# A post-layernorm transformer layer on eight cores: ScalarE's copy of the x2 transposes placed before its wait for the variance

### What is the reference?

```python
def _layernorm(x, axis=-1, eps=1e-5):
    m = jnp.mean(x, axis=axis, keepdims=True)
    v = jnp.var(x, axis=axis, keepdims=True)
    return (x - m) / jnp.sqrt(v + eps)

def attn(x, Wq, Wk, Wv, Wo):                       # attention over features, not positions
    q, k, v = x @ Wq, x @ Wk, x @ Wv
    scores = einsum('bes,bfs->bef', qT, kT) / sqrt(64)
    out = einsum('bef,bfs->bes', softmax(scores), vT)
    return swapaxes(out, 1, 2) @ Wo

def ffn(x, w1, b1, w2, b2):                        # D_MODEL 2048, D_FF 8192
    # absmean_quant: sign(w) where |w| >= 0.7 * mean(|w|), else 0
    h = gelu(x @ absmean_quant(w1).T + b1)
    return h @ absmean_quant(w2).T + b2

# L0_attn_x: (8, 2048, 2048) f32
x = _layernorm(x + attn(x, ...))                   # called x2 in the kernel
x = _layernorm(x + ffn(x, ...))
```

### What was edited?

In ScalarE's loop over the sixteen tiles the call of `x2T_out(m - 2)`, which waits for the transposes of tile m-2 and copies them from PSUM, is moved from behind the activation that writes x2b of tile m to the head of the iteration, in front of the wait for the variance of tile m. Nothing else differs.

```diff
             for m in range(nE):
                 p = m % 2
+                if m >= 2:
+                    x2T_out(m - 2)
                 s.wait_ge(v_var, m + 1)
                 if m >= 2:
                     s.wait_ge(v_rs, m - 1)
@@
                 s.activation(x2b[:, p * 2048:p * 2048 + 2048], zbuf[:, p * 2048:p * 2048 + 2048], AF.Identity,
                              bias=mr[:, p:p + 1], scale=rstd[:, p:p + 1]).then_inc(a_xb, 1)
-                if m >= 2:
-                    x2T_out(m - 2)
                 s.wait_ge(v_x2, m + 1)
```

### Where does the old version spend its time?

The page is one execution under the profiler, slowest core; times in us unless marked ns, Lnnn a source line. Parts: engine busy times, 40 slices in busy tenths (PEclk is TensorE's granted clock), DMA queues, the critical chain, the costliest instruction groups (busy, mean ns, idle before and its releaser), DMA issues.

```text
span 3246.8 us, 35669 instructions; the slowest of 8 cores (3234.0 to 3246.8 us)
## 1 busy us (share of the span) xinstructions
PE 3039.8 (94%) x14045; PEld 1396.5 (43%) x14330; DVE 1241.2 (38%) x1230; ACT 584.2 (18%) x789; POOL 0.2 (0%) x4
## 2 busy tenths in 40 slices
PE   5999899999999866659999999999999999999998
PEld 2544344444444333324444444444444444444443
DVE  3200033311222543345555546555333334633336
ACT  0145422365022111112111111111100000000000
POOL 0000000000000000000000000000000000000000
PEclk9999999999999988889999999999999999999999
DMA  9556556798255633336777998877442424742322
GB/s 281 167 162 189 190 186 233 247 317 266 81 190 188 202 125 135 117 116 223 230 232 231 288 276 268 236 228 229 144 185 78 156 78 161 267 156 78 152 81 117
DMA packets 145750, 607.49 MB, mean 187 GB/s; under 512 B 16304, under 2 KB 16432, under 8 KB 135216
## 3 DMA queue, kind: packets, MB, share of 16 engines
q1 hardware_dynamic: 112896, 503.37, 48.7%
q10 hardware_dynamic: 32688, 101.82, 8.4%
HBM read 504.46 MB, written 100.66 MB: 186 GB/s over the span
## 4 chain that ended last, share of the span: by engine, by line
PE 91%; DVE 3%; issue 2%; DMA 2%; ACT 1%; DVEq 0%; ACTq 0%; SPq 0%
PE ps L478 27%; PE ps L501 26%; PE ps L449 7%; PE ps L371 7%; PE ps L414 7%; PE ps L393 7%; PE ps L345 6%; PE ps L297 3%; DMA fring<-x_tm 2%; PE ps L428 1%; ACT x2T L777 1%; DVE zbuf L639 1%; DVE oacc L717 0%; DVE bst L689 0%; DMA fring<-wq_t 0%
## 5 line engine op out<-in xcount | busy, mean ns | idle before, releaser
L478 PE MATMUL ps<-x2T,w1q 128*128 128x512 bf16 x4013 | 880.3, 380 | 4.5 <-issue 0.2
L501 PE MATMUL ps<-w2g,hg 128*128 128x512 bf16 x4014 | 879.9, 379 | 4.3
L478 PEld LDWEIGHTS ps<-x2T,w1q 128*128 128x128 bf16 x4096 | 400.1, 98 | 484.1 <-issue 0.8
L501 PEld LDWEIGHTS ps<-w2g,hg 128*128 128x128 bf16 x4096 | 400.0, 98 | 484.0
L717 DVE TENSOR_TENSOR oacc<-ps,oacc 128x2048 f32<-128x2048 f32 x128 | 293.2, 2291 | 542.7 <-PE ps L501 516.6
L531 DVE TENSOR_SCALAR msk<-fring,thr 128x1024 bf16<-128x1024 f32 x250 | 178.8, 750 | 393.6 <-DMA w2q_h<-w2q 193.2
L748 ACT ACTIVATE fring<-fring 128x1024 f32<-128x1024 f32 x256 | 269.4, 1054 | 296.0 <-DMA fring<-w2t 253.1
L819 ACT ACTIVATE hst<-ps,b1sb 128x1024 bf16<-128x1024 f32 x128 | 142.5, 1113 | 733.1 <-PE ps L478 727.3
L449 PE MATMUL ps<-m,lring 128*128 128x512 bf16 x1000 | 237.7, 399 | 2.3 <-issue 1.3
L345 PE MATMUL ps<-wkb,gmat 128*128 128x512 bf16 x1002 | 226.0, 384 | 9.9 <-DVE gmat L554 7.7
L371 PE MATMUL ps<-tmat,lring 128*128 128x512 bf16 x1004 | 220.1, 379 | 1.0
(11 more groups left out here) (58 smaller groups left out, 794.9 us busy)
## 6 DMA issues: line engine op xcount, KB each, us to landing
fring<-w_t SPq DMA_DIRECT2D x256, 512.0 KB, 5.9
fring<-w2t SPq DMA_DIRECT2D x256, 512.0 KB, 6.7
w2g<-w2q_h SPq DMA_DIRECT2D x16, 4096.0 KB, 14.7
fring<-x_tm SPq DMA_DIRECT2D x64, 512.0 KB, 6.5
h_h<-hst ACTq DMA_DIRECT2D x128, 256.0 KB, 4.2
w2q_h<-w2q ACTq DMA_DIRECT2D x64, 512.0 KB, 4.6
hg<-h_h SPq DMA_DIRECT2D x16, 2048.0 KB, 19.3
fring<-wk SPq DMA_DIRECT2D x32, 512.0 KB, 7.4
```

What stands on the lines that cost most here:

```text
L478: mm = t.matmul(bank(b + c), w1q[:, (f % NW1Q) * 2048 + k * P:(f % NW1Q) * 2048 + k * P + P], x2T[:, hs * 16384 + k * HALF + c * 512:hs * ...
L501: mm = t.matmul(bank(st + c), hg[:, k * HALF + j * P:k * HALF + j * P + P], wg[:, k * E + c * 512:k * E + c * 512 + 512], start=(k == 0), ...
```

### What were the times without the change?

| what | before |
|---|---|
| time, median of 3 runs | 3249.92 us (3249.5 to 3251.11) |
| the profiled execution: its own time | 3248.38 us |
| its span (slowest core; all cores 3234.0 to 3246.8) | 3246.8 us |
| granted TensorE clock, mean of the slowest core | 0.975 |
| PE busy | 3039.8 us (94%) |
| DVE busy | 1241.2 us (38%) |
| ACT busy | 584.2 us (18%) |

### What did the forecast say?

The prediction took TensorE's waits for ScalarE's copy in the x2 stage to lie on the path that sets the end. It summed 3249.9 - 134.3 - 35 + 5 = 3086 us, with a range of 3076 to 3112 us.

### Did it help?

The edit saved 5.0% of the run time.

The changed kernel is faster: the ratio of its time to that of before is 0.9497, with a 95% interval of 0.9474 to 0.952. Its times are 3085.02 and 3087.20 us, against a median of 3249.71 us before (3248.14 to 3251.11); two further executions, in which one die was held at a lower granted clock, are left out. The difference is about 164 us, 5.0%.

A forecast was written before the change was run, and what follows sets the result against it.

The forecast's parts named there:

- All of the wait would go: In the x2 stage, TensorE's idle time before each tile's transposes, waiting for ScalarE's copy, would vanish: 134.3 us over fourteen tiles.
- The clock would give back 35 us: In the x2 stage, without gaps a tile's transposes and matmuls take 14.8 instead of 17.3 us: 35 us over fourteen tiles.
- 5 us were kept back for new waits: An allowance of 5 us, added to the forecast time for new short waits, as VectorE and transfers fit with little room.
- The doubt about VectorE and the transfers: At a period of about 15 us, VectorE's 12 us a tile and transfers of about 210 GB/s fit, with little room.
- Nothing would be lost behind the stage: The 134.3 us of waiting in the x2 stage lie wholly on the path that sets the kernel's end.
- The strongest way to no gain: In the x2 stage, TensorE waits for the ring's loads instead: time stays near 3250 us; chance of within 0.2%: 0.02.

### Why was the prediction right?

The main cause of the measured gain: ScalarE's copy of the transposes of tile m-2 now ends while TensorE still runs the matmuls of tile m. Before, it began only when VectorE and ScalarE had worked through tile m, and TensorE sat idle for 8.88 us in a usual tile. Its wait for the copy fell from 134.3 us to 0.5 us. Nearly all the rest of the 164.6 us, about 28 us, came from the clock, which no longer fell in the gaps.

**All of the wait would go.** The forecast took away the 134.3 us; 133.8 us went. The reasoning was that the inputs of the copy and of the transposes had been ready since the tile before, so that only ScalarE's order held them up. Putting the copy between the square root and x2b left a gap of 5.61 us and a gain of only 1.7%, and leaving the call in its old place but letting it copy tile m-1 gave the whole gain (ratio 0.9487). So the time at which the copy ends decides, and not its place as such.

**The clock would give back 35 us.** It gave back about 28 us, so the mechanism was right and the size too high. The profile has 30.8 us less of TensorE's time outside the wait; 2.2 us of this are the last 0.17 us of each tile's matmuls, which overlap with the transposes behind them where no gap stands between. The forecast took the 17.3 us of one tile's transposes and matmuls against 14.8 us; 14.7 us came after the change. But by the starts of their rows the fourteen tiles behind a gap took 16.1 to 17.8 us besides the wait, 16.9 us on average, so the tile chosen had lost more than most; and the matmuls behind the last gap belong to the next stage and lost only 0.65 us. That the clock is a cause of its own was shown by filling the gaps with 38 matmuls whose results nobody used, with the copy as late as before: the kernel was 0.7% faster (ratio 0.993, 0.9912 to 0.9948) and the stage 23.8 us shorter. In the windows of the kernel before, one tile shows it directly (length, busy of each engine, then PEclk, DMA share, GB/s):

```profile
1235.40:1244.00 8.60, 0.00 (x0) 0.01 (x1) 7.77 (x10) 4.14 (x3) 0.00 (x0) 0.69 0.58 183
1244.00:1249.00 5.00, 4.76 (x23) 2.86 (x25) 0.00 (x0) 0.00 (x0) 0.00 (x0) 0.50 0.51 210
1249.00:1253.00 4.00, 4.00 (x20) 1.84 (x19) 0.00 (x0) 0.00 (x0) 0.00 (x0) 1.00 0.00 0
```

The granted clock falls during the idle stretch. The transposes and the first matmuls run at 0.50, which is 1.2 GHz, and then 1.00, 2.4 GHz, is granted again. The Trainium skill, "TensorE: Matmul & The Clock Gate", Part 1, says that the clock has these two levels, the lower one after idleness, and gives start-to-start times of 55.6 and 215.7 ns for matmuls of 128 and 512 columns at the higher one; the trace agrees, with 13.81 us for 64 matmuls (215.8 ns each) and 0.89 us for 16 transposes (55.6 ns each) in the chain of waits after the change.

**5 us were kept back for new waits.** Only 0.5 us appeared, one wait for the copy, in the first tile in which VectorE also quantizes w1, which delays the f32 tile that ScalarE stores before it copies. The doubt about VectorE and the transfers was hardly needed. VectorE has 10.2 us of work in a usual tile's 14.7 us, where the forecast said about 12, and the transfers reached 221 GB/s over the stage without TensorE ever waiting for its rows. The forecast was -134.3 - 35 + 5 = -164.3 us, and -133.8 - 30.8 = -164.6 us came. That the sums agree so closely is in part luck: the 35 us were 4.2 us more than the 30.8 us that came outside the wait, the reserve was 4.5 us more than the 0.5 us of new wait, and the two have opposite signs.

**Nothing would be lost behind the stage.** The work after it took 1783.7 us before and 1783.6 us after. The strongest way to no gain that the forecast named, loads that cannot follow the shorter period, did not show.

### What carries over to other kernels?

When an engine runs in the order of its program, ask of each instruction that frees a buffer which newer work stands ahead of it. A copy whose input has long been ready should not stand behind a wait for the tile that has just ended; either move it forward, or let the same place serve a newer tile. A gap in front of TensorE can cost more than its own length, so price the slow matmuls behind it too: here the 134.3 us of gaps cost about another 28 us, a fifth on top.

### What did the runs show of the hardware?

The clock's loss did not shrink with the gap. With gaps of 8.88 us in a usual tile the transposes and matmuls of the stage took 265.5 us, and with gaps of 5.61 us they took 266.4 us, against 234.7 us without gaps (about 2 us of the difference are the overlap named above). Even gaps of 3.26 us were followed by slow work: the windows over those tiles show 0.93, and the transposes behind them took 1.66 and 1.87 us instead of 1.06. Filled gaps that left 0.68 us idle, and 1.03 us in two tiles, kept the clock at 1.00: the transposes behind them took 1.05 us. So shortening the gaps from 8.88 to 5.61 us brought back their own length and none of the clock. Gaps between 1.03 and 3.26 us were not tried.
